# Attention scores from bf16 thirds, stacked four to a 32-row group through a DRAM table

### What is the reference?

```python
q, k, v = (heads(z @ W.T + b) for z, W, b in ((layernorm(x), Wq, bq), (ctx, Wk, bk), (ctx, Wv, bv)))
attn = einsum('bhqd,bhkd->bhqk', q, k)      # x 1/sqrt(8), but for layer 0; rotary q and k in layer 3
attn = where(causal, attn, NEG)             # layer 0
attn = where(mask, -1e9, attn)              # layer 2; layers 1 and 3 have no mask
x = x + merge(einsum('bhqk,bhkd->bhqd', softmax(attn), v)) @ Wo.T + bo
```

### What does the change do?

Queries and keys are split by GpSimd into three bf16 parts whose sum is the float32 value. SyncE stores the parts in a DRAM table and loads them back so that each group of 32 rows holds, for one head, four slots of 8 features, with the parts put in slots such that one 32-row matmul sums four products of parts (0x0, 0x1, 1x0, 1x1), and a second one four more (0x2, 2x0, 1x2, 2x1). The scores for the maximum take the first matmul alone, the turned scores both. So each head is a matmul of its own, 32 rows, 128 columns, bf16. The block-diagonal copies go. Heads are numbered otherwise, by a permutation of Wv, bv and Wo on the host. Two inputs that are needed only early move into other buffers.

```diff
-    c.qbd, c.kbd = scratch(nc, own, f"h{layer}", dict(qbd=([P, 2, 4, GN], F32), kbd=([P, 2, 4, GN], F32)))
+    c.pieces = thirds = Thirds(nc, c, layer, own)
+class Thirds:
+    QUERY, KEY = 0, 1
+    RING, OPS = 3, 4
+    SLOTS = (((0, 0, 1, 1), (0, 2, 1, 2)), ((0, 1, 0, 1), (2, 0, 2, 1)))
+    EARLY = 3
+        self.jobs = [(self.KEY, 0), (self.KEY, 1), (self.QUERY, 0), (self.QUERY, 1)]
+        self.jobs += [(side, g) for g in range(2, NG) for side in (self.KEY, self.QUERY)]
+def thirds_first(nc, c, s, pool, n):
+    side, g = s.jobs[n]
+    whole = (c.qT, c.keys[s.layer])[side][:, g * GN:(g + 1) * GN]
+    if n >= 2:
+        pool.wait_ge(s.stored[n % 2], 16 * (n // 2))
+    nc.gpsimd.tensor_copy(s.pieces[:, n % 2, 0, :], whole).then_inc(s.made, 1)
+    pool.wait_ge(s.made, s.OPS * n + 1)
+    nc.gpsimd.tensor_tensor(s.rest, whole, s.pieces[:, n % 2, 0, :], ALU.subtract).then_inc(s.made, 1)
+def thirds_rest(nc, c, s, pool, n):
+    pool.wait_ge(s.made, s.OPS * n + 2)
+    nc.gpsimd.tensor_copy(s.pieces[:, n % 2, 1, :], s.rest).then_inc(s.made, 1)
+    pool.wait_ge(s.made, s.OPS * n + 3)
+    nc.gpsimd.tensor_tensor(s.pieces[:, n % 2, 2, :], s.rest, s.pieces[:, n % 2, 1, :],
+                            ALU.subtract).then_inc(s.made, 1)
+def thirds_sync(nc, c, s, sp, n, turned_jobs=None):
+    side, g = s.jobs[n]
+    table = c.thirds[side][:, :, g * GN:(g + 1) * GN]
+    sp.wait_ge(s.made, s.OPS * (n + 1))
+    sp.dma_start(table, s.pieces[:, n % 2]).then_inc(s.stored[n % 2], 16)
+    sp.wait_ge(s.stored[n % 2], 16 * (n // 2 + 1))
+    if g >= s.RING:
+        sp.wait_ge(turned_jobs, 4 * GT * (g - s.RING + 1))
+    spread = table.rearrange("(j m) s n -> m j s n", j=4)
+    for half in range(2):
+        for k in range(4):
+            sp.dma_start(s.rings[side][k::4, g % s.RING, half], spread[:, :, s.SLOTS[side][half][k], :]
+                         ).then_inc(s.landed[side][g % s.RING], 16)
...
@@ project: vector
-            expand(c.kbd, c.keys[layer])
-            dve.wait_ge(q_ready, 1)
-            expand(c.qbd, c.qT)
@@ attend: tensor
-            def score_heads(t, n):
+            def score_head(t, n, j):
+                job, r, g = 4 * t + n, rows(SCORE_ROWS[n]), t // GT
+                if n == 0 and j == 0 and t % GT == 0:
+                    for landed in thirds.landed:
+                        pe.wait_ge(landed[g % 3], 16 * 8 * (g // 3 + 1))
+                if j == 0 and job >= 3:
                     pe.wait_ge(maxed, job - 2)
-                return nc.tensor.matmul(score_bank[job % 3], c.qT[r, tokens(t)], c.kbd[r, t // GT % 2, :, within(t)],
-                                        start=True, stop=not masked)
+                return nc.tensor.matmul(score_bank[job % 3][:, j * P:(j + 1) * P], queries[r, g % 3, 0, j, within(t)],
+                                        keys[r, g % 3, 0, j, within(t)], start=j == 0, stop=not masked and j == 3)
...
-                for n in jobs:
-                    if live(s):
-                        last = score_heads(s, n)
-                    if live(st):
-                        turned_heads(st, n)
+                for j in range(4):
+                    for n in jobs:
+                        if live(s):
+                            last = score_head(s, n, j)
+                        if live(st):
+                            turned_head(st, n, j, 0)
+                for j in range(4):
+                    for n in jobs:
+                        if live(st):
+                            turned_head(st, n, j, 1)
@@ attend: gpsimd
+            thirds_first(nc, c, thirds, pool, thirds.EARLY)
+            thirds_rest(nc, c, thirds, pool, thirds.EARLY)
             for i in range(NT + 2):
                 parts(i - 1)
                 spread_values(i - 2)
-                expand(i // GT + 1, i % GT)
+                n = thirds.EARLY + 1 + i // 2
+                if n < len(thirds.jobs):
+                    (thirds_rest if i % 2 else thirds_first)(nc, c, thirds, pool, n)
```

More of the change, by code:

```diff
@@ L232, in context_vector, with __init__ @@
     nc.vector.tensor_tensor(c.keys[s.layer][:, g * GN:(g + 1) * GN], s.rot[:, 0], s.rot[:, 1], ALU.add).then_inc(s.k_ready, 1)
+class Thirds:
[3 more added lines that the diff above has]
+    EARLY = 3
+    def __init__(self, nc, c, layer, own):
+        self.layer = layer
+        self.jobs = [(self.KEY, 0), (self.KEY, 1), (self.QUERY, 0), (self.QUERY, 1)]
+        self.jobs += [(side, g) for g in range(2, NG) for side in (self.KEY, self.QUERY)]
+        self.made, *self.stored = semaphores(nc, c, f"t{layer}", "made st0 st1")
+        landed = semaphores(nc, c, f"t{layer}", "q0 q1 q2 k0 k1 k2")
+        self.landed = (landed[0:3], landed[3:6])
+        self.rings = tuple(scratch(nc, own, f"t{layer}", dict(
+            q=([P, self.RING, 2, 4, GN], BF16), k=([P, self.RING, 2, 4, GN], BF16))))
+        spare = c.gates.rearrange("p t e -> p (t e)")
+        self.pieces = spare[:, 0:3 * GN].bitcast(BF16).rearrange("p (b s n) -> p b s n", b=2, s=3)
+        self.rest = spare[:, 3 * GN:4 * GN]
@@ L259, in cols, with _ @@
             return slice(g * GN, (g + 1) * GN)
+        @block.sync
+        def _(sp):
+            for n in range(thirds.EARLY):
+                thirds_sync(nc, c, thirds, sp, n)
+        @block.gpsimd
+        def _(pool):
+            for n in range(thirds.EARLY):
+                if n == 2:
+                    pool.wait_ge(q_ready, 1)
+                thirds_first(nc, c, thirds, pool, n)
+                thirds_rest(nc, c, thirds, pool, n)
         @block.vector
@@ L272, in normalize @@
                 last.then_inc(xn_ready, 1)
-            def expand(wide_of, of):
-                for j in range(4):
-                    nc.vector.tensor_scalar(wide_of[:, 0, j, :], of[:, cols(0)], c.head_of[:, j:j + 1], None, ALU.mult)
             if rope:
@@ L377, in attend @@
     causal, masked = layer == 0, layer in (0, 2)
-    (keys_wide, queries_wide, scores, maxed, hi_ready, parts_ready, mt_psum, mt_ready, st_psum, exp_ready, vx_ready,
+    (scores, maxed, hi_ready, parts_ready, mt_psum, mt_ready, st_psum, exp_ready, vx_ready,
      pv_psum, pv_ready, back_psum, rd_ready, n_ready, at_psum, at_ready, y_psum, bo_added, x_ready,
@@ L381, in attend @@
         nc, c, f"a{layer}",
-        "kx qx s max hi parts mtp mt st exp vx pvp pv back rd n atp at y bo x bn link")
+        "s max hi parts mtp mt st exp vx pvp pv back rd n atp at y bo x bn link")
     wo = c.wa[:, layer, 3, :]
@@ L392, in attend @@
     SCORE_ROWS, TURNED_ROWS = (0, 1, 2, 3), (2, 3, 0, 1)
+    thirds = c.pieces
+    queries, keys = thirds.rings
     def live(t):
@@ L407, in attend, with _, turned_head @@
             hm=([P, 2, NT], F32)))
+        @block.sync
+        def _(sp):
+            for n in range(thirds.EARLY, len(thirds.jobs)):
+                thirds_sync(nc, c, thirds, sp, n, st_psum)
         @block.tensor
         def _(pe):
-            def score_heads(t, n):
[L413 to L416, removed]
-                    pe.wait_ge(maxed, job - 2)
-                return nc.tensor.matmul(score_bank[job % 3], c.qT[r, tokens(t)], c.kbd[r, t // GT % 2, :, within(t)],
-                                        start=True, stop=not masked)
[L421 to L425, removed]
+            def score_head(t, n, j):
[4 more added lines that the diff above has]
+                if j == 0 and job >= 3:
+                    pe.wait_ge(maxed, job - 2)
+                return nc.tensor.matmul(score_bank[job % 3][:, j * P:(j + 1) * P], queries[r, g % 3, 0, j, within(t)],
+                                        keys[r, g % 3, 0, j, within(t)], start=j == 0, stop=not masked and j == 3)
+            def turned_head(t, n, j, half):
+                job, r, g = 4 * t + n, rows(TURNED_ROWS[n]), t // GT
+                if j == 0 and half == 0 and job >= 3:
                     pe.wait_ge(exp_ready, job - 2)
-                nc.tensor.matmul(turned_bank[job % 3], c.keys[layer][r, tokens(t)], c.qbd[r, t // GT % 2, :, within(t)],
-                                 start=True, stop=False)
+                nc.tensor.matmul(turned_bank[job % 3][:, j * P:(j + 1) * P], keys[r, g % 3, half, j, within(t)],
+                                 queries[r, g % 3, half, j, within(t)], start=half == 0 and j == 0,
+                                 stop=False)
             def masks(s, r, bank, side, stop):
@@ L439, in fill @@
                 jobs = (2 * half, 2 * half + 1)
-                for n in jobs:
-                    if live(s):
-                        last = score_heads(s, n)
-                        if not masked:
-                            last.then_inc(scores, 1)
-                    if live(st):
-                        turned_heads(st, n)
+                for j in range(4):
+                    for n in jobs:
+                        if live(s):
+                            last = score_head(s, n, j)
+                            if j == 3 and not masked:
```

(23 more changed lines are left out.)

### What does the profiler show before the change?

The page is one execution under the profiler, slowest core; times in us unless marked ns, Lnnn a source line. Parts: engine busy times, 40 slices in busy tenths (PEclk is TensorE's granted clock), DMA queues, the critical chain, the costliest instruction groups (busy, mean ns, idle before and its releaser), DMA issues. The chain is left out here.

```text
span 1438.6 us, 36709 instructions
## 1 busy us (share of the span) xinstructions
PE 1194.4 (83%) x13655; PEld 798.7 (56%) x13663; DVE 872.6 (61%) x2226; ACT 662.0 (46%) x1633; POOL 475.8 (33%) x965
## 2 busy tenths in 40 slices
PE   7999997999899988799649999984799995486640
PEld 4566665566466656499625555543366655354430
DVE  4577766455678865633454555546678865893335
ACT  4265665222466664166432444442466666252210
POOL 0254520100155510534223343300155520167860
PEclk9699999999899998899868999997799995695555
DMA  6000001910000003123100000001000003403337
GB/s 196 1 3 3 3 3 34 279 52 1 1 2 3 3 9 126 46 84 95 56 17 1 3 3 2 3 5 56 0 2 3 3 2 101 168 38 55 52 40 292
DMA packets 70666, 66.43 MB, mean 46 GB/s; under 512 B 10656, under 2 KB 63968, under 8 KB 69728
## 3 DMA queue, kind: packets, MB, share of 16 engines
q1 hardware_dynamic: 62304, 54.67, 11.7%
q0 software_dynamic: 8192, 9.45, 3.5%
HBM read 39.65 MB, written 24.43 MB: 45 GB/s over the span
## 5 line engine op out<-in xcount | busy, mean ns | idle before, releaser
L531 DVE TENSOR_REDUCE a_m<-psum 128x4 f32<-128x512 f32 x512 | 329.7, 686 | 197.7 <-PE psum L434 87.0
L573 ACT ACTIVATE a_pt<-psum 128x512 f32<-128x512 f32 x512 | 294.2, 600 | 268.5 <-PE psum L462 268.5
L418 PE MATMUL psum<-h_kbd,v_sb 32*128 32x512 f32 x1024 | 317.4, 673 | 14.4 <-PEq L249 11.4
L427 PE MATMUL psum<-h_qbd,k_T 32*128 32x512 f32 x768 | 231.6, 658 | 0.0
L471 PE MATMUL psum<-a_pt,v_x 128*32 128x128 f32 x4096 | 139.2, 277 | 1.0 <-ACT a_at L601 1.0
L618 POOL CAST max_parts<-a_m 128x16 bf16<-128x16 f32 x128 | 25.3, 198 | 339.6 <-DVE a_m L531 339.6
L462 PEld LDWEIGHTS psum<-a_mt,minus_sb 32*128 32x128 bf16 x2048 | 86.4, 94 | 84.2 <-issue 69.5
L418 PEld LDWEIGHTS psum<-h_kbd,v_sb 32*128 32x128 f32 x1024 | 90.5, 192 | 64.9 <-issue 37.1
L471 PEld LDWEIGHTS psum<-a_pt,v_x 128*32 128x32 f32 x4096 | 104.6, 110 | 14.8 <-issue 1.8
L462 PE MATMUL psum<-a_mt,minus_sb 32*128 32x128 bf16 x2048 | 109.4, 216 | 0.0
L642 POOL TENSOR_SCALAR h_kbd<-k_T,head_of 128x512 f32<-128x512 f32 x84 | 57.3, 695 | 132.1 <-SPq L403 132.1
(11 more groups left out here) (282 smaller groups left out, 2459.8 us busy)
## 6 DMA issues: line engine op xcount, KB each, us to landing
sum_rows<-zero_row SPq DMA_DIRECT2D x1, 8448.0 KB, 37.3
end_sums<-sum_rows SPq DMA_DIRECT2D x16, 512.0 KB, 9.7
w_up<-in_f_up SPq DMA_DIRECT2D x1, 4096.0 KB, 18.1
slots_x<-zero_row SPq DMA_DIRECT2D x2, 1536.0 KB, 9.9
e_xb<-slots_x SPq DMA_DIRECT2D x48, 64.0 KB
slots_y<-e_y SPq DMA_DIRECT2D x48, 64.0 KB
w_w<-in_f_w SPq DMA_DIRECT2D x1, 2064.0 KB, 9.0
ctx_T<-in_ctxT SPq DMA_DIRECT2D x4, 512.0 KB, 6.0
```

Source lines behind the costliest of these rows:

```text
L418: return nc.tensor.matmul(score_bank[job % 3], c.qT[r, tokens(t)], c.kbd[r, t // GT % 2, :, within(t)], start=True, stop=not masked)
L427: nc.tensor.matmul(turned_bank[job % 3], c.keys[layer][r, tokens(t)], c.qbd[r, t // GT % 2, :, within(t)], start=True, stop=False)
L531: nc.vector.reduce_max(m[:, t % 2, 4 * r:4 * r + 4], score_bank[job % 3].rearrange("p (h k) -> p h k", h=4), AX).then_inc(maxed, 1)
L573: nc.scalar.activation(pt[:, t % 2, 4 * r:4 * r + 4, :].rearrange("p h q -> p (h q)"), turned_bank[job % 3], ACT.Exp, scale=scale).then_in ...
```

### How long did it take before?

| what | value |
|---|---|
| median of three runs | 1438.79 us (1437.41 to 1440.62) |
| span of the profiled execution | 1438.6 us |
| PE busy | 1194.4 us, 83% |
| DVE busy | 872.6 us, 61% |
| ACT busy | 662.0 us, 46% |
| POOL busy | 475.8 us, 33% |
| PE busy, in the 60 us from 60, 420 and 840 us (attention of layers 0, 1, 2) | 60.00 each |
| granted TensorE clock there | 0.91, 1.00, 1.00 |
| DMA share there | 1% each |
| all attention scores (512 reductions of 128x512) | 686 ns each |

### What was predicted before the run?

The prediction took TensorE to bound attention, with VectorE limiting after the change. Savings of 35 us (layers 1 and 3), 27 (layer 0) and 29 (layer 2), 91 in all, less some 20, gave 1368 us, range 1338 to 1422.

### What happened to the run time?

Run time stayed within half a per cent, down by 0.43%.

The changed kernel takes 1433.87 us (median of six runs, 1429.32 to 1436.57), the kernel before 1439.84 us beside it: ratio 0.9957, 95% interval 0.9939 to 0.9974. So it is faster by 0.4%, some 6 us, where I had forecast 71 us.

A forecast was written before the change was run, and what follows sets the result against it.

The forecast's parts named there:

- The score matmuls of a half tile fall from 0.97 to 0.5 us of TensorE: In each attention half tile, bf16 matmuls replace four float32 ones: 0.97 to 0.5 us, so 0.94 us less a tile.
- The eight matmuls with third parts: In each half tile, the 8 further bf16 matmuls over two groups of rows were estimated at about 0.25 us.
- VectorE then limits, with 3.75 us a tile in layers 1 and 3: Attention, layers 1 and 3: VectorE needs 3.6 us without waits; 3.75 us a tile expected, 35 us saved over 64 tiles.
- 5.1 was forecast: Attention in layer 2, with masks: a tile falls from 6.0 to 5.1 us, 29 us saved over 32 tiles.
- SyncE's nine issues and a store's round trip fit under two tiles: SyncE's queue in attention: 9 x 0.43 = 3.9 us plus a store's round trip, under the 7.5 us of two tiles.
- the other side: SyncE's chain at 1.0 us an issue: 11.5 us a job, 5.75 us a tile, kernel about 1550 us; chance one in ten.
- Some 20 us off for the first loads of a layer and for uneven waits: Some 20 us taken off the saving, for loads that must land before a layer's first score and for uneven waits.
- Layer 0 at 3.95 us a tile: Attention in layer 0, with causal matmuls: a tile falls from 4.8 to 3.95 us, 27 us saved over 32 tiles.

### Why was the prediction wrong?

The main cause: TensorE got faster than its new supply. Queries and keys go through a DRAM table in jobs: one side's group of four tiles is stored, the store's landing is waited for, and eight loads bring it back, all in series on SyncE. In the changed kernel TensorE waits 75.3 us for these loads, 28.5 of them ahead of the first scores of three layers and 46.8 inside attention. Where 71 us were forecast, the two traces differ by 8, and layers 1 and 3 account for 48 of the 63 us between: they lost 13 us together where 35 had been forecast as gain. With the supply repaired (four loads instead of eight, both stores ahead of the loads, the first queries' loads ahead of the second keys'), the same arithmetic takes 1360.8 us, ratio 0.947 to the kernel before (0.944 to 0.951), and TensorE waits 6.4 us.

- **The score matmuls of a half tile fall from 0.97 to 0.5 us of TensorE: right.** They measured 0.46 us. The eight matmuls with third parts, estimated at 0.25 us, cost 0.2 us: with them left out of the repaired kernel layer 2 went from 5.0 to 4.6 us a tile.
- **VectorE then limits, with 3.75 us a tile in layers 1 and 3: right in kind, a little high.** A tile whose keys and queries are there in time takes 3.4 us in layers 1 and 3. With the eight matmuls left out as well it still takes 3.4 us, and VectorE is busy 29.4 of 30 us. By the prediction's own sum TensorE would need 4.3 - 0.94 = 3.4 us too, so the two lie close together. Layer 2 took 5.0 us where 5.1 was forecast.
- **SyncE's nine issues and a store's round trip fit under two tiles: this step failed.** The prediction took 0.43 us an issue from the kernel's other small transfers, so 3.9 us, plus a trip of some 2.5 us (11.5 - 9 x 1.0, by its own sum for the other side), against 7.5 us for two tiles. The issues took 0.6 us each (median 605 ns), some of them 1 to 2 us, so that eight loads took 5.1 to 7.6 us; and 3 to 5 us went by in series from the store's issue to the first load. In layer 1 that made 9.7 us for a job, one job for every two tiles, 4.9 us a tile. A tile wants 3.4 us. So layers 1 and 3 ran at the pace of the supply and became slower than before (144 against 136 us), while layer 2, at 5.0 us a tile, got all of its gain (28 us, forecast 29). The faster tile made it worse: the bar to clear was 6.8 us, not 7.5.
- **Shown, not only argued.** Halving what each load moves from the fourth group of a layer on, with as many loads, left the time at 1432.8 us, so it is not the bytes while there are eight loads. Halving the number of loads at the same bytes gave 1389.9 us; taking the store's trip out of the series, at the same loads, 1391.7 us. Leaving the loads out from the fourth group on gave 1374.4 us, with 3.4 us a tile in layers 1 and 3. Bytes came in only behind the issues: with four loads, half of the bytes gave 1359.2 us instead of 1389.9, since the store waits behind the loads.
- **The other side, SyncE's chain as the limit, was named with the right mechanism and a wrong price.** It was priced at 1.0 us an issue and 1550 us, with one chance in ten; the issue cost 0.6 us and the kernel came out at 1433.9 us. Between 0.43 us (all well) and 1.0 us (a disaster) lay the case that happened, and it had no chance of its own.
- **Some 20 us off for the first loads of a layer and for uneven waits: near in size, by the mechanism named, but with no working behind it.** The starts alone (from a layer's last score to the next layer's first) cost 25 us: three jobs of 8 to 9 us go ahead of a layer's first score, in series, and the queries are the third. With the loads merged, the stores paired and the order changed this is gone: 548.6 us in sum against 548.8 before the change.
- **Layer 0 at 3.95 us a tile: too low.** Its quick tiles take 3.8 us, but its tiles took 4.5 us on average, 141 us in all, and no repair changed that. With neither loads nor stores from the fourth group on it took 128.5 us. So some 13 us of its loss come with the traffic; some 8 us more remain open.

### What carries over to other kernels?

When a change makes an engine faster by feeding it through a queue, compute the supply's period as a chain, with every issue and every landing that is waited for in series, and compare it with the time that the consumer will need after the change, not with what it needs now. Take the price of an issue from a transfer of the same kind and set one half above it as a case of its own. If the supply is late, count issues before bytes: fewer, larger transfers, a landing that overlaps with others and an earlier first load brought here 73 us, where half the bytes alone brought nothing. Then look at what the waited transfer stands behind: with the issues few, half the bytes were worth 31 us.

### What did the runs show of the hardware that I had not expected?

- A load's issue on SyncE's queue had a median of 600 to 605 ns and a minimum of 577, whether it moved 64, 128 or 256 KB, while other transfers of 64 KB in this kernel took 0.43 us. The Trainium skill, "Perfetto Trace Analysis", section "DMA Instruction — HWDGE (DVE, Sync)", says that such a record ends when the descriptors are handed over, not when data have moved; the trace agrees, with 0.6 us of issue and a load landing 2.7 us after its start. Why these issues take longer than 0.43 us is open.
- In layer 1 a store right behind four merged loads (1 MB) took 4.0 to 6.7 us from its issue until loads could follow; behind half as many bytes 2.6 to 4.9 us; behind eight loads of the same bytes, issued over a longer time, 3.0 to 5.0 us. Merging thus moved a part of the wait from the issues to the landing: two jobs took 19.8 us in the stretch shown of the changed kernel and 18.6 us with merged loads.
- With the new transfers TensorE had 10.2 us of idle time in layer 0 which no semaphore explains; without their loads from the fourth group on 4.7 us, without their stores too 2.3 us. That stage has the most TensorE instructions per us (2,899 matmuls and as many weight loads in the 100 us from 80 us), and in its trace a 16 KB instruction transfer comes every 4 to 5 us (22 in the 100 us from 60 us). That these are linked is plausible and wasn't shown: with 16 matmuls a tile fewer such idle time went from 5.9 us to nothing in layer 1, but stayed in layer 0 (13.7 and 13.6 us).
- Where TensorE waited for loads, its granted clock in the 60 us from 420 us was 0.84 on average instead of 1.00, so a part of the time ran at 1.2 instead of 2.4 GHz; with the supply repaired it was 0.97. The waits thus cost more than their own length: in layer 1 the same 3,042 matmuls kept TensorE busy 117.3 us, at a clock of 0.83 on average, and 107.3 us, at 0.92, with neither loads nor stores from the fourth group on.
